# A two-layer LoRA and ternary feed-forward kernel: another order in its opening, x1 tiles ahead of adapter rows, a split operand load, final stores from two queues

## What was changed

On every engine the opening's order moves: tiles 2 and 3 of the layer-0 weight are prepared after mixes 0 and 1, tiles 4 and 5 after mixes 4 and 5 (before: 2 to 5 after mixes 0 to 3), the factors are turned one tile later, and two of the first four w_gate pieces are loaded after tile 7, with the first sums at tiles 9 and 12. ScalarE's later sums move ahead, the stores of adapter 1's first rows go behind the first conversion of the routed LoRA inputs, and the last two sums behind both. VectorE puts residual 0 between the two conversions. In the loop over tiles, x1 (residual, high, low, store) comes ahead of the adapter rows on ScalarE and VectorE, and SyncE loads the x tile t+1 ahead of the rows of t. TensorE turns two of three kinds of quantized block 2 ahead of the wait for the last z. The first operand of the down product is loaded in parts: tiles 2 to 9 before the last store to the scratch, tiles 0, 1 and 10 after it. In the last group, the second half of each output tile is stored from ScalarE's queue.

```diff
-FACTORS_AT = 6
+FACTORS_AT = 7
+W0_AFTER = {0: 2, 1: 3, 4: 4, 5: 5}
@@ SyncE
             for t in range(NT):
-                if t < 6:
+                if t < 4:
                     load_w0(t)
                 load_mix(t)
+                if t in (5, 6):
+                    load_w0(t - 1)
...
             def layer0(i):
                 for s in range(2):
                     t = 2 * i + s
-                    sp.wait_ge(acc_released, t - 1)
-                    load_pair(x_nat[s], x_loaded[s], t)
-                    if isinstance(t, int) and t == 12:
+                    if not isinstance(t, int) or t + 1 < NT:
+                        sp.wait_ge(acc_released, t)
+                        load_pair(x_nat[1 - s], x_loaded[1 - s], t + 1)
+                    if isinstance(t, int) and t + 1 == 12:
                         load_rank(0)
...
+                    load_rows(i, s, t)
...
             store_wa(sp, NP - 2, 1, IC - 3)
+            sp.wait_ge(wb_stored, 16 * (NP - 1))
+            for kind in range(3):
+                sp.wait_ge(q_turned[kind], IC - 1)
+            first = STEPS[0][1]
+            sp.dma_start(ring_b[1][:, 2:NP - 1], wb_dram[first][:, 2:NP - 1]).then_inc(step_loaded[1], 16)
             store_wb(sp, NP - 1)
...
                 if g == 0:
-                    load_products(0, STEPS[0][1])
+                    for part in (slice(0, 2), slice(NP - 1, NP)):
+                        sp.dma_start(ring_b[1][:, part], wb_dram[first][:, part]).then_inc(step_loaded[1], 16)
@@ TensorE
             for t in range(NT):
                 mix(t)
-                if t < 4:
-                    prep_w0(t + 2)
+                if t in W0_AFTER:
+                    prep_w0(W0_AFTER[t])
...
+            turn_q(2, 0, 1, (0, 1))
             pe.wait_ge(z_low, NSLOT)
-            turn_q(2, 0, 1)
+            turn_q(2, 0, 1, (2,))
@@ ScalarE
-                    if t < 4:
-                        high_w0(t + 2)
+                    if t in W0_AFTER:
+                        high_w0(W0_AFTER[t])
...
+                    if t == 7:
+                        for p in range(2):
+                            load_gate(p)
                     if t == 12:
-                        for p in range(NGATE):
+                        for p in range(2, NGATE):
                             load_gate(p)
+                    if t in (9, 12):
+                        sum_gate((t - 9) // 3)
...
             sum_gate(5)
             sum_gate(6)
+            sum_gate(7)
+            sum_gate(8)
             gate_sqrt(3)
-            for p in range(7, 11):
+            for p in range(9, 13):
                 sum_gate(p)
             act.wait_ge(gap_ready, 1)
             act.activation(row[:, 5, :], row[:, 4, :], ACT.Exp).then_inc(gate_exp, 1)
-            for p in range(11, NPIECE_G):
-                sum_gate(p)
...
-            prep_part(1, 2)
-            act.wait_ge(gate_summed, NPIECE_G)
+            used = field(act, F_USED, 0, NADP)
+            with act.If(used > 1):
+                for q in range(4):
+                    w_part(8 + q, q, stores(2), loads(2))
+            for p in range(13, NPIECE_G - 2):
+                sum_gate(p)
+            act.wait_ge(gate_summed, NPIECE_G - 2)
             for i in range(2):
                 act.wait_ge(tmpw_transposed, i + 1)
                 high(tmpw_t[:, 0, i * D:(i + 1) * D], pair[2][:, :], 1.0).then_inc(tmpw_high, 1)
+                if i == 0:
+                    with act.If(used > 1):
+                        for q in range(4):
+                            store_w(8 + q, q)
+            for p in range(NPIECE_G - 2, NPIECE_G):
+                sum_gate(p)
...
             with act.Fori(2, NT // 2) as i:
                 for s in range(2):
+                    x1_part(2 * i + s, s)
                     prep_part(i, 2 * i + s)
-                    x1_part(2 * i + s, s)
...
+            rows = [field(act, F_PERM, 2 * (NT - TPG + tt) + 1, NB - 1) for tt in range(TPG)]
+            for tt in range(TPG):
+                act.wait_ge(out12_done if tt < 2 else out21_done, 2 * NG - 1 + tt % 2)
+                act.dma_start(out_rows[ds(rows[tt] * SEQ, SEQ), :], res[tt][SEQ:P, :]).then_inc(out_stored[tt], 16)
@@ VectorE
+            prep_low(1, 2)
+            for i in range(2):
+                v.wait_ge(tmpw_high, i + 1)
+                low(tmpw_t[:, 1, i * D:(i + 1) * D], pair[2][:, :], 1.0, tmpw_t[:, 0, i * D:(i + 1) * D])\
+                    .then_inc(tmpw_low, 1)
+                if i == 0:
+                    residual(0, 0, pair[0])
             residual(1, 1, pair[1])
...
             with v.Fori(2, NT // 2) as i:
                 for s in range(2):
                     residual(2 * i + s, s, pair[s])
+                    low_x1(2 * i + s)
                     prep_low(i, 2 * i + s)
-                    low_x1(2 * i + s)
```

More of the change, by code:

```diff
@@ L443, in load_w @@
             def load_w(rows, r, slot):
-                if isinstance(r, int) and r < NPREP0:
+                if isinstance(r, int) and r < NPREP0 + 4:
                     wait_if(sp, w_transposed, r - 3)
@@ L466, in _ @@
             for t in range(NT):
-                if t < 6:
+                if t < 4:
                     load_w0(t)
                 load_mix(t)
+                if t in (5, 6):
+                    load_w0(t - 1)
                 if t == 1:
                     sp.dma_start(gw1_nat[0:GH, :], gw1).then_inc(factors_loaded, 16)
-                if t == 4:
+                if t == 3:
                     sp.dma_start(lora_a_nat, lora_a.rearrange("e (k q) r -> (e k) (q r)", q=P)).then_inc(factors_loaded, 16)
@@ L493, in load_rank, with load_rows @@
                                        w1s_dram[r].rearrange("o p n -> (o p) n")).then_inc(w1_loaded, 16)
+            def load_rows(i, s, t):
+                used = field(sp, F_USED, 0, NADP)
+                row_i = field(sp, F_ADP, i, NADP - 1) * D
+                with sp.If(used > i):
+                    for q in range(4):
+                        load_w(w1_rows[ds(row_i + (4 * s + q) * P, P), :], NPREP0 + 4 * t + q, q)
             def layer0(i):
@@ L497, in layer0 @@
                     t = 2 * i + s
-                    sp.wait_ge(acc_released, t - 1)
-                    load_pair(x_nat[s], x_loaded[s], t)
-                    if isinstance(t, int) and t == 12:
+                    if not isinstance(t, int) or t + 1 < NT:
+                        sp.wait_ge(acc_released, t)
+                        load_pair(x_nat[1 - s], x_loaded[1 - s], t + 1)
+                    if isinstance(t, int) and t + 1 == 12:
                         load_rank(0)
[L502 to L513, removed]
-                sp.wait_ge(acc_released, t - 1)
[L515 to L521, removed]
+                    load_rows(i, s, t)
+            load_rows(1, 0, 2)
+            for t in range(2, 5):
+                sp.wait_ge(acc_released, t - 1)
+                load_pair(x_nat[t % 2], x_loaded[t % 2], t)
+            load_rows(1, 1, 3)
+            with sp.Fori(2, 5) as i:
                 layer0(i)
-            for i in range(6, NT // 2):
+            for i in range(5, NT // 2):
                 layer0(i)
@@ L578, in store_out @@
                 sp.dma_start(out_rows[ds(b0 * SEQ, SEQ), :], res[tt][0:SEQ, :]).then_inc(out_stored[tt], 16)
-                sp.dma_start(out_rows[ds(b1 * SEQ, SEQ), :], res[tt][SEQ:P, :]).then_inc(out_stored[tt], 16)
+                if g < NG - 1:
+                    sp.dma_start(out_rows[ds(b1 * SEQ, SEQ), :], res[tt][SEQ:P, :]).then_inc(out_stored[tt], 16)
             sp.wait_ge(wb_stored, 16 * NP)
@@ L994, in unit @@
                 s_bank = (s + g) % 2
-                pe.wait_ge(step_loaded[s], 16 * i + 16 * (9 * g - 5 + s))
+                pe.wait_ge(step_loaded[s], 16 * i + 16 * (9 * g - 5 + s) + 32 * s)
                 if isinstance(i, int) and i == 0:
@@ L1028, in down @@
                     r = (q + 1) % 2
-                    pe.wait_ge(step_loaded[r], 16 * (q // 2 + 1))
+                    pe.wait_ge(step_loaded[r], 16 * (q // 2 + 1) + 32 * r)
                     for part in ((range(0, NP - 1), range(NP - 1, NP)) if j == 0 else (range(NP),)):
@@ L1184, in _ @@
             tmp_part(1)
+            tmp_part(2)
             rank0_part(3)
-            tmp_part(2)
             tmp_part(3)
@@ L1191, in _ @@
             tmp_part(4)
-            sum_gate(0)
+            sum_gate(2)
             tmp_part(5)
+            sum_gate(3)
+            tmp_part(6)
             rank0_part(4)
-            tmp_part(6)
+            tmp_part(7)
             rank0_part(5)
-            tmp_part(7)
-            sum_gate(1)
             tmp_part(8)
             gate_sqrt(1)
-            sum_gate(2)
+            sum_gate(4)
             tmp_part(9)
@@ L1209, in _ @@
             tmp_part(12)
-            sum_gate(3)
+            sum_gate(5)
             tmp_part(13)
-            sum_gate(4)
+            sum_gate(6)
             tmp_part(14)
@@ L1219, in _ @@
```

(13 more changed lines are left out.)

## The computation

```python
# layer 0: per batch element a 64x64 mix of the sequence, then linear + gated LoRA (top 2 of 8 experts)
W = L0_cond_weights[itok_B_0_15];  y = einsum('bct,bcd->bdt', x, W)
h = relu(layernorm(y @ gw1.T + gb1));  gates = h @ gw2.T + gb2          # per token
top_v, top_i = top_k(gates, 2);  top_g = softmax(top_v)
w = onehot * top_g * (counts <= capacity)
tmp = einsum('ni,eir->enr', y, lora_A) * w
x = x + y @ weight.T + einsum('enr,ero->no', tmp, lora_B) / 16
# layer 1: per batch element one of 8 adapters (ids 3..7), then a ternary gate/up/down block
z = einsum('bsi,boi->bso', x, L1_cond_weight[itok_B_3_7])
def bitlinear(x, w):
    s = mean(abs(w));  return x @ (round(clip(w / (s + 1e-5), -1, 1)) * s).T
x = x + bitlinear(bitlinear(z, w_gate) * bitlinear(z, w_up), w_down)     # inner size 2752
```

## Baseline

| | us |
|---|---|
| median of three runs | 1349.04 |
| lowest, highest | 1348.71, 1351.86 |
| the profiled execution's own time | 1350.37 |
| its span | 1348.7 |
| TensorE busy | 1312.9 |
| VectorE, ScalarE, GpSimd busy | 715.3, 398.1, 155.8 |
| share of TensorE on the chain that ended last | 83% |
| share of DMA on that chain | 7% |

### Profiler output for the unedited kernel

The page is one execution under the profiler, slowest core; times in us unless marked ns, Lnnn a source line. Parts: engine busy times, 40 slices in busy tenths (PEclk is TensorE's granted clock), DMA queues, the critical chain, the costliest instruction groups (busy, mean ns, idle before and its releaser), DMA issues.

```text
span 1348.7 us, 24068 instructions
## 1 busy us (share of the span) xinstructions
PE 1312.9 (97%) x8736; PEld 833.1 (62%) x8737; DVE 715.3 (53%) x1163; ACT 398.1 (30%) x460; POOL 155.8 (12%) x111
## 2 busy tenths in 40 slices
PE   7997999999999999999989999999999999999998
PEld 7863544444444555555534888844888844888743
DVE  6685455211455557888763455572455581455521
ACT  4565334101111257888720112120111220121100
POOL 4100000001011000000000133210123310222310
PEclk9998999999999999999999999999999999999999
DMA  9895899929998759999774644355633365543354
GB/s 319 289 374 191 302 394 405 259 89 251 277 263 220 219 176 327 358 356 356 233 259 145 223 152 163 125 196 181 223 134 139 125 234 178 190 163 143 125 200 148
DMA packets 166131, 307.00 MB, mean 228 GB/s; under 512 B 91026, under 2 KB 123090, under 8 KB 158578
## 3 DMA queue, kind: packets, MB, share of 16 engines
q1 hardware_dynamic: 147362, 239.10, 53.9%
q10 hardware_dynamic: 14352, 44.03, 8.9%
q0 software_dynamic: 4352, 23.01, 4.7%
HBM read 218.03 MB, written 67.11 MB: 211 GB/s over the span
## 4 chain that ended last, share of the span: by engine, by line
PE 83%; DMA 7%; DVE 5%; ACT 2%; issue 1%; ACTq 1%; DVEq 0%; SPq 0%
PE pair L1016 29%; PE pair L1054 20%; PE pair L879 13%; PE pair L935 10%; DMA region_q<-in_L_cond_weight 6%; PE pair L794 5%; PE pair L693 2%; PE pair L925 2%; DVE region_q L1462 2%; PE pair L758 1%; ACT region_q L1088 1%; PE pair L801 1%; PE pair L988 1%; ACT act_t L1088 1%; DMA region_q<-wb_scratch 0%
## 5 line engine op out<-in xcount | busy, mean ns | idle before, releaser
L1016 PE MATMUL pair<-act_t,region_q 128*128 128x256 f16 x3528 | 386.1, 273 | 0.0
L1016 PEld LDWEIGHTS pair<-act_t,region_q 128*128 128x128 f16 x3528 | 345.0, 98 | 41.5
L1054 PE MATMUL pair<-region_q,region_w 128*128 128x512 f16 x1232 | 268.7, 381 | 4.1 <-DMA region_q<-wb_scratch 4.1
L1054 PEld LDWEIGHTS pair<-region_q,region_w 128*128 128x128 f16 x1232 | 120.5, 98 | 151.2 <-DMA region_q<-wb_scratch 4.6
L879 PE MATMUL pair<-region_w,act_t 128*128 x816 | 178.9, 379 | 0.0
L678 POOL TENSOR_TENSOR region_w<-region_q,region_w 128x1792 f32 (+1 forms) x33 | 118.3, 3586 | 518.2 <-ACT region_w L1350 518.2
L794 PE MATMUL pair<-region_w,act_t 128*128 128x512 f16 x768 | 170.6, 379 | 0.0
L935 PE MATMUL pair<-act_t,region_q 128*128 128x512 f16 x672 | 148.6, 379 | 0.0
L879 PEld LDWEIGHTS pair<-region_w,act_t 128*128 x816 | 79.8, 98 | 92.7
L1356 ACT ACTIVATE region_q<-pair 128x512 f32<-128x512 f32 x30 | 17.9, 597 | 376.9 <-PE pair L1016 376.9
L794 PEld LDWEIGHTS pair<-region_w,act_t 128*128 (+1 forms) x768 | 75.0, 98 | 86.8 <-DVE region_q L1701 0.2
(11 more groups left out here) (208 smaller groups left out, 1035.9 us busy)
## 6 DMA issues: line engine op xcount, KB each, us to landing
region_q<-wa_scratch SPq DMA_DIRECT2D x30, 1792.0 KB, 7.3
region_q<-wb_scratch SPq DMA_DIRECT2D x28, 1408.0 KB, 6.1
region_q<-in_L_cond_weight SPq DMA_DIRECT2D x40, 512.0 KB, 10.2
w1s_scratch<-region_q ACTq DMA_DIRECT2D x40, 512.0 KB, 7.2
wa_scratch<-region_q SPq DMA_DIRECT2D x21, 896.0 KB, 6.4
wb_scratch<-region_q SPq DMA_DIRECT2D x11, 896.0 KB, 4.2
region_q<-in_L_ffn_w_gate SPq DMA_DIRECT2D x19, 512.0 KB, 5.6
region_q<-in_L_ffn_w_up SPq DMA_DIRECT2D x19, 512.0 KB, 6.5
```

What stands on the lines that cost most here:

```text
L1016: mm = pe.matmul(bank(s_bank, b)[:, (1 - h) * HALF:(2 - h) * HALF], ring_a[s][:, h, o_a, k], moving[a], start=(opens and (h == 1 or alone) ...
L1054: mm = pe.matmul(bank(s_bank, b), iop[:, a, p, o_a, tp * P:(tp + 1) * P], ring_b[r][:, p], start=(opens and p == 0 and a == 0), stop=(not ...
```

## Expected

The prediction took TensorE as the bound, busy for 1312.9 of 1348.7 us. Its terms, 8.5 + 2 + 2 + 1 + 4 + 0.6 = 18 us, gave 1331 us, range 1323 to 1340.

## Measured

Faster: a run takes 1.6% less time than it did.

The changed kernel takes 1328.8 us, median of 4 runs (1328.47 to 1330.95), against 1349.26 us for four of the kernel before; the ratio is 0.984, with a 95% interval of 0.9823 to 0.9856: a gain of 1.6%, small but clear of the noise. The forecast was 1331 us, 1323 to 1340.

A forecast was written before the change was run, and what follows sets the result against it.

The forecast's parts named there:

- ScalarE's late conversion of the routed tokens: First routed product: 6 us of wait, 1.5 us of clock and most of a 1.0 us gap return, 8.5 us.
- Opening: Between 20 and 80 us: the reordered opening wins half of about 4 us of TensorE idle time, 2 us.
- the transfers of adapter rows set the pace: Loop over tiles, 160 to 243 us: DMA share 1.03 is the limit; x1 ahead of the rows returns 2 us.
- The split operand: First down product: loading 3 of 11 tiles last saves half the load's time, 3 us, plus 1 us of clock.
- Transposes ahead of z: Wait for z: two thirds of the transposes moved ahead hide 1 us of a 1.7 us wait.
- The last store from a second queue: End of the kernel: issuing the last store from a second queue gives 0.6 us.
- The feared contention of early x and w_gate transfers: Early w_gate and x loads crowd the DMA engines, each residual some 2 us later over ten tiles: 1355 us, slower 0.02.

## Review

### Why the prediction was right, and which of its steps were not

**The main cause, as forecast: ScalarE's late conversion of the routed tokens.** Before, TensorE waited 6.4 us for the first routed product, because ScalarE first finished its w_gate sums and then converted and stored four adapter rows. The prediction gave this 8.5 us, the largest of six terms: 6 us of wait, 1.5 us of lowered clock, and most of a 1.0 us gap at the next residual. From the last main products ahead of the routed one to the first turn of x1, TensorE took 16.8 us before (117.79 to 134.57) and 7.4 us after (114.92 to 122.29), so 9.4 us were gained. The experiment bears it out: with the w_gate sums and the end order of ScalarE both put back in the changed kernel, the wait was 6.1 us, the granted clock fell to 0.66 over 120 to 130 us, and the time rose from a ratio of 0.984 to 0.9902. That is 8.4 us of the 20.5 us gained, and 6.9 us by the two profiled spans. The clock's part was well sized: behind the 6.4 us wait of the kernel before, the six products took 2.74 us instead of 1.47 and the eight transposes 1.51 instead of 1.04, 1.7 us together, and the twelve products after them ran at full speed. The Trainium skill ("TensorE: Matmul & The Clock Gate", Part 1: The HAM clock gate) says that matmuls of 512 columns start 426.7 ns apart at 1.2 GHz and 215.7 ns apart at 2.4 GHz. The trace agrees: before, at a granted clock of 0.50, the six and the transposes behind them start 2.54 us apart, 423 ns for each product, and after, at a clock of 1.00, 1.31 us apart, 218 ns each.

**A step that was not examined: which of the two moves brings it.** The prediction named the sums taken ahead and the conversions sent before the stores side by side, as if both were needed. To a large part they are substitutes. With early sums and the old end order, the wait was 1.9 us and the clock stayed full (ratio 0.9858); with the old sums and the new end order, it was 0.17 us (ratio 0.9842, the full change within the noise). The new end order alone carries the gain. The early sums bring 1.8 us in the gate inputs (27.31 us, 29.14 without them); what they cost in the mixes, 0.9 us in these two traces (58.11 and 57.22 us), is within what one opening differs by from trace to trace.

**Opening: 2 us forecast, 2.9 us measured, by another way.** The forecast took half of "about 4 us of idle time between 20 and 80 us". That reading was low: TensorE was busy for 52.5 of these 60 us, so 7.5 us were idle. The mixes ended 1.2 us later (first gate inputs at 58.11 us, 56.88 before), and the gate inputs behind them took 4.1 us less (27.31 us, 31.41 before): the waits for ScalarE's copies, 3.3 us in five, were gone. About 1.8 us of the 4.1 come from the early sums; the rest was not separated between a gate input moved ahead of a row and adapter rows loaded as soon as their slot is turned. The mixes lost time in two ways that the forecast had only as a danger. TensorE was idle for 12.7 us in them, 10.6 before, with the DMA share over 20 to 80 us at 1.00 (0.90 before); and the granted clock fell to 0.61 and 0.54 between 37 and 41 us, where it had stayed at 1.00. Two kernels with the same order of mixes, both with the w_gate loads late, started their gate inputs 2.5 us apart (54.71 and 57.22 us); the clock fell to 0.71 over 35 to 40 us in the later one and not in the other. So a microsecond here is at the edge of what one trace shows. The new places of the weight tiles showed no loss: with the old places the kernel took 1331.69 us, which is within the noise of the full change.

**The step that failed: "the transfers of adapter rows set the pace", so only half of the waits return.** In the loop over tiles the prediction read a DMA share of 1.03 and 398 GB/s as the limit and gave the new order 2 us, half of 4.1 us of waits in six; one of the six, 1.0 us, already stood in its first term, so the loop's own were 3.1 us in five. The kernel after runs the same stretch, 160 to 215 us, at a share of 1.02 and 408 GB/s with TensorE busy for 55.00 of 55 us. What held TensorE was the order on ScalarE and VectorE: x1's two conversions stood behind the tile's last row and ahead of the next residual, which tied TensorE to each round of rows. With x1 put behind the rows again on these two engines alone, the waits for the residual were 3.2 us, the stretch from the routed product to layer 1 took 174.10 us instead of 169.76, and the kernel 1333.19 us. So the term is 4.3 to 4.4 us, more than twice the forecast, and the earlier x load shows no part in it. It is more than the listed waits, for a tile with such a wait lost some 0.2 us beside it. The transfers did matter for the rows themselves: after the change VectorE's last row of each tile still comes 12.3 to 12.9 us after the one before, beside 12.53 us that TensorE needs for a tile. The order untied TensorE from that round; that the rows would be the next limit is likely, but no run shows it.

**The split operand: 4 us forecast, 5.0 measured.** The wait fell from 4.1 to 0.7 us, and the clock behind it stayed up: 66.65 us for the 308 matmuls, 68.34 before. Loaded whole again, they took 69.19 us and the kernel 1334.91 us. The last part took 2.63 us where the whole took 6.49, a little better than the "half" assumed, and the mechanism was as forecast.

**Transposes ahead of z: 1 us forecast, about 0.2 us kept.** At that place TensorE's next products did come 0.8 us earlier: from the same transposes to the next gate and up product 12.53 us passed (478.86 to 491.39), 13.33 before (495.58 to 508.91). Then a new wait of 0.5 us for ScalarE stood at the next block. In both traces VectorE quantizes that block only after the last z in its own order, so the deadline seems to have moved one block on and taken most of the gain back. No run put this move back alone.

**The last store from a second queue: 0.6 us forecast, nothing measured.** The two halves were issued at 1344.50 and 1345.17 us before and at 1322.62 and 1322.63 us after, 0.67 us closer. From the last matmul's end to the end of the span it was 5.17 us and 5.13 us. Both halves then move at the same time, and SyncE's took 3.7 us to land instead of 3.0. The step took the issue time for the limit, and the two transfers together took as long as before. The Trainium skill ("DMA: Bandwidth & Descriptors", Issuing engines are not separate DMA queues) says that transfers of all issuing engines run on the same 16 DMA engines and interleave, and that a second engine saves only issue time. The trace agrees: 0.67 us of issue time went, and the end came no sooner.

The time came out 2.2 us below the forecast. Four terms were under-sized: the loop by 2.4 us, the split by 1.0, the routed product by 0.9 and the opening by 0.9. Two small ones did not arrive, z (0.8 us short) and the store (0.6). With them the six terms make 21.9 us, which is the difference of the two profiled spans; the medians differ by 20.5 us. The feared contention of early x and w_gate transfers was real but small: some 2 us more idle time in the mixes, and TensorE waited for no residual in the loop.

### What to carry to other kernels

When an engine runs one program in order, ask at each wait of the bottleneck engine what that engine had queued ahead of the one conversion that is awaited: moving that conversion ahead of stores and optional work recovered the largest part here, and once it had moved, earlier optional work added almost nothing. A DMA share near 1.0 beside a wait does not show that the waiting engine must be bound to the transfers; follow the program from the landed tile to the release, and count what stands between. Size a gap with its clock behind it: gaps of 4.1 to 6.4 us cost another 1.7 to 2.8 us here, and one of 1.9 us none.

### What the runs showed of the hardware

The clock behind a gap was not the same from run to run: after the same 4.1 us wait, the same 308 matmuls took 68.34 us in the kernel before and 69.19 us in the changed kernel with the operand loaded whole; and the wait of 6.4 us in the kernel before cost 1.7 us behind it, the 6.1 us with sums and end order put back 2.8 us. The granted clock also fell with no long wait beside it: to 0.61 over 37 to 39 us of the mixes in the kernel after, where no wait of the 17 us ahead of it was longer than 1.1 us. Two stores of 256 KB issued together landed no sooner in the end than two issued 0.67 us apart: the span ended 4.35 us and 4.39 us after VectorE's last operation (at 1322.45 and 1344.31 us). And DMA moved more data in the stretch where nothing waited for it (408 GB/s, share 1.02) than where each tile's rows were on the chain (398 GB/s, share 1.03).
